# A gated recurrence over 512 steps: weights loaded by partition quarters over two queues, and the total of x placed behind the candidate's product

**Trace summary.** The page is one execution under the profiler, slowest core; times in us unless marked ns, Lnnn a source line. Parts: engine busy times, 40 slices in busy tenths (PEclk is TensorE's granted clock), DMA queues, the critical chain, the costliest instruction groups (busy, mean ns, idle before and its releaser), DMA issues.

```text
span 2289.4 us, 238869 instructions
## 1 busy us (share of the span) xinstructions
PE 2185.6 (95%) x107827; PEld 1801.9 (79%) x107827; DVE 1751.5 (77%) x8225; ACT 1325.9 (58%) x4623; POOL 689.5 (30%) x1546
## 2 busy tenths in 40 slices
PE   0289999999999999999999999999999999999999
PEld 0178888888888888888888888888888888888888
DVE  2368878777777787777777777778777777787777
ACT  1156666566566665666656656666566666665664
POOL 0023333333333333333333333333333333333332
PEclk9999999999999999999999999999999999999999
DMA  2301011011111101101101101110110110110100
GB/s 100 108 20 37 19 37 37 19 37 37 26 30 37 36 20 37 37 19 37 37 19 38 37 22 34 37 32 24 37 37 19 37 37 19 37 38 19 37 19 19
DMA packets 144705, 78.19 MB, mean 34 GB/s; under 512 B 8356, under 2 KB 139940, under 8 KB 144548
## 3 DMA queue, kind: packets, MB, share of 16 engines
q1 hardware_dynamic: 144548, 76.84, 13.0%
HBM read 43.25 MB, written 33.55 MB: 34 GB/s over the span
## 4 chain that ended last, share of the span: by engine, by line
PE 95%; SPq 4%; DMA 0%; issue 0%; ACT 0%
PE p_bank L275 44%; PE c_bank L265 20%; PE banks L302 16%; PE banks L311 15%; SPq L153 3%; SPq L148 1%; DMA x_nat<-in_x_dram 0%; SPq L163 0%; PE p_bank L284 0%; SPq L159 0%; ACT x_abs L381 0%
## 5 line engine op out<-in xcount | busy, mean ns | idle before, releaser
L275 PE MATMUL p_bank<-w_hi,x_t 128*32 128x384 f16 x16480 | 1187.8, 326 | 0.0
L275 PE MATMUL p_bank<-w_lo,x_t 128*32 128x384 f16 x8240 | 703.8, 326 | 0.0
L275 PEld LDWEIGHTS p_bank<-w_hi,x_t 128*32 128x32 f16 x16480 | 462.9, 97 | 157.5 <-issue 2.6
L265 PEld LDWEIGHTS c_bank<-u,reset_t 128*32 128x32 f32 x32768 | 487.3, 110 | 91.5 <-DVE reset_t L629 72.5
L265 PE MATMUL c_bank<-u,reset_t 128*32 128x64 f32 x32768 | 549.9, 219 | 3.4 <-issue 3.4
L236 POOL TENSOR_TENSOR result<-x_nat,state 128x128 f32<-128x128 f32 x512 | 234.0, 457 | 998.5 <-DVE h_lo L601 996.8
L422 ACT ACTIVATE gate_r<-banks,gates_down 128x64 f32<-128x64 f32 x1024 | 265.6, 310 | 372.6 <-PE banks L302 343.3
L222 POOL TENSOR_TENSOR kept<-keep,state 128x128 f32<-128x128 f32 x512 | 237.2, 463 | 555.5 <-ACT keep L425 555.5
L431 ACT ACTIVATE gate_c<-c_bank 128x64 f32<-128x64 f32 x1024 | 228.3, 223 | 295.7 <-PE c_bank L265 295.5
L627 DVE TENSOR_TENSOR reset<-gate_r,state 128x64 f32<-128x64 f32 x1024 | 208.6, 204 | 205.6 <-ACT gate_r L422 198.1
L418 ACT ACTIVATE h_hi<-h_t 128x64 f16<-128x64 f32 x1024 | 260.9, 255 | 146.3 <-DVE h_t L659 78.4
(11 more groups left out here) (68 smaller groups left out, 2749.8 us busy)
## 6 DMA issues: line engine op xcount, KB each, us to landing
x_nat<-in_x_dram SPq DMA_DIRECT2D x256, 128.0 KB, 3.0
out_dram<-result SPq DMA_DIRECT2D x252, 128.0 KB, 2.8
w_stage<-in_L_cond_W_r_dram SPq DMA_DIRECT2D x4, 256.0 KB
w_stage<-in_L_cond_W_z_dram SPq DMA_DIRECT2D x4, 256.0 KB
w_stage<-in_L_cond_W_dram SPq DMA_DIRECT2D x4, 256.0 KB
u<-in_L_cond_U_z_dram SPq DMA_DIRECT2D x4, 256.0 KB
u<-in_L_cond_U_r_dram SPq DMA_DIRECT2D x4, 256.0 KB
c_w<-in_L_cond_C_r_dram SPq DMA_DIRECT2D x4, 256.0 KB
```

The costliest lines, as they stand in the source:

```text
L265: last = nc.tensor.matmul(c_bank[part(j), a, 0:N // HALVES], reset_t[:, part(q)], u[:, C, q, half_cols(j, a)], start=False, stop=q == Q - ...
L275: last = nc.tensor.matmul(p_bank[k][part(j), 0:G * N], x_t[:, c, part(q), a], w[b][:, :, q, cols(j)], start=f == 0, stop=f == GROUPS - 1, ...
```

**Old kernel.**

- time, median of 3: 2290.5 us (2290.14 to 2290.77)
- profiled execution: 2291.26 us, span 2289.4 us
- PE busy: 2185.6 us, 95%
- PEld busy: 1801.9 us, 79%
- DVE busy: 1751.5 us, 77%
- ACT busy: 1325.9 us, 58%
- POOL busy: 689.5 us, 30%
- DMA: 78.19 MB, mean 34 GB/s

**Reference program.**

```
vz, vr, vh = cond @ C_z + b_z, cond @ C_r + b_r, cond @ C + b
xz, xr, xh = x @ W_z, x @ W_r, x @ W            # each (32, 512, 512)
for t in range(512):
    z  = sigmoid(xz[:, t] + h @ U_z + vz)
    r  = sigmoid(xr[:, t] + h @ U_r + vr)
    hh = tanh(xh[:, t] + (r * h) @ U + vh)
    h  = (1 - z) * h + z * hh
    out[:, t] = x[:, t] + h
```

**Change tried.**

`load_weights` takes the issuing queue. A transfer is now one partition quarter (32 partitions with four rows of 2 KB each, 256 KB), where it was one group q over all 128 partitions (256 KB, one row of 2 KB in each). SyncE issues quarters 0 and 2, ScalarE quarters 1 and 3; ScalarE issues the W, U_z and U_r parts before its first work on x, and the C and U parts before its conversions of weights. In the steps that have it, `total_x` moves from ahead of the projection's first three groups to behind the candidate's product, and since the projection has by then begun its bank with the start flag, the total is formed without it.

```diff
+    BY_QUEUE = {nc.sync.engine: (0, 2), nc.scalar.engine: (1, 3)}
...
+        def load_weights(queue, tile, source, done):
+            rows = source.rearrange("(j q s) e -> j s q e", j=J, q=Q)
+            for p in BY_QUEUE[queue.engine]:
+                queue.dma_start(tile[part(p)], rows[p]).then_inc(done, 16)
...
-            def load_weights(tile, source, done):
-                rows = source.rearrange("(j q s) e -> q j s e", j=J, q=Q)
-                for q in range(Q):
-                    sp.dma_start(tile[:, q], rows[q]).then_inc(done, 16)
-
-            load_weights(w_stage[:, R], W_r, s_w_in[R])
-            load_weights(w_stage[:, Z], W_z, s_w_in[Z])
+            load_weights(sp, w_stage[:, R], W_r, s_w_in[R])
+            load_weights(sp, w_stage[:, Z], W_z, s_w_in[Z])
             load_x(0, 0)
-            load_weights(w_stage[:, C], W_h, s_w_in[C])
+            load_weights(sp, w_stage[:, C], W_h, s_w_in[C])
...
-            def total(out, ones, of):
+            def total(out, ones, of, first=True):
                 for n, column in enumerate(of):
                     for j in range(J):
-                        last = nc.tensor.matmul(out[part(j)], ones[:], column, start=n == 0, stop=n == len(of) - 1,
+                        last = nc.tensor.matmul(out[part(j)], ones[:], column, start=first and n == 0, stop=n == len(of) - 1,
                                                 skip_group_check=True)
...
                 pe.wait_ge(c_seeded, now)
-                if c == TOTAL_STEP:
-                    total_x(TOTAL_STEP % 2, 0, 0, pe.snap(m + (tt // SET + 3)))
                 pe.wait_ge(x_t_ready, pe.snap(s + 3))
                 project(k, (c + 2) % SET, 0, BEFORE_C)
                 candidate_product([(reset_t_ready, a) for a in halves])
+                if c == TOTAL_STEP:
+                    total_x(TOTAL_STEP % 2, 0, 0, pe.snap(m + (tt // SET + 3)), False)
                 project(k, (c + 2) % SET, BEFORE_C, GROUPS)
...
+            load_weights(act, w_stage[:, R], W_r, s_w_in[R])
+            load_weights(act, w_stage[:, Z], W_z, s_w_in[Z])
+            load_weights(act, w_stage[:, C], W_h, s_w_in[C])
+            load_weights(act, u[:, Z], U_z, s_u_in[Z])
+            load_weights(act, u[:, R], U_r, s_u_in[R])
             act.wait_ge(x_in[0], 16 * J)
             sum_x(0, 1)
             act.wait_ge(x_summed, 1)
             sum_x(1, 2)
+            for g, c in enumerate((C_r, C_z, C_h)):
+                load_weights(act, c_w[:, g], c, s_c_in[g])
+            load_weights(act, u[:, C], U_h, s_u_in[C])
```

More of the change, by code:

```diff
@@ L148, in load_x @@
                     sp.dma_start(x_nat[j][part(p)], x_rows[n, p]).then_inc(x_in[j], 16)
-            def load_weights(tile, source, done):
-                rows = source.rearrange("(j q s) e -> q j s e", j=J, q=Q)
-                for q in range(Q):
-                    sp.dma_start(tile[:, q], rows[q]).then_inc(done, 16)
-            load_weights(w_stage[:, R], W_r, s_w_in[R])
-            load_weights(w_stage[:, Z], W_z, s_w_in[Z])
+            load_weights(sp, w_stage[:, R], W_r, s_w_in[R])
+            load_weights(sp, w_stage[:, Z], W_z, s_w_in[Z])
             load_x(0, 0)
-            load_weights(w_stage[:, C], W_h, s_w_in[C])
+            load_weights(sp, w_stage[:, C], W_h, s_w_in[C])
             sp.dma_start(cond_nat[:], cond.rearrange("b (j e) -> j b e", j=J)).then_inc(s_cond_in, 16)
-            load_weights(u[:, Z], U_z, s_u_in[Z])
-            load_weights(u[:, R], U_r, s_u_in[R])
+            load_weights(sp, u[:, Z], U_z, s_u_in[Z])
+            load_weights(sp, u[:, R], U_r, s_u_in[R])
             for g, b in enumerate((b_r, b_z, b_h)):
@@ L164, in _ @@
             for g, c in enumerate((C_r, C_z, C_h)):
-                load_weights(c_w[:, g], c, s_c_in[g])
-            load_weights(u[:, C], U_h, s_u_in[C])
+                load_weights(sp, c_w[:, g], c, s_c_in[g])
+            load_weights(sp, u[:, C], U_h, s_u_in[C])
             for n in range(1, BUFS):
@@ L289, in clear_bits, with total_x @@
                 nc.tensor.matmul(cells, zeros[:, 0:P], zeros[:, 0:N], start=True, stop=True).then_inc(s_bits, 1)
-            def total_x(k, c, of, sets):
+            def total_x(k, c, of, sets, first=True):
                 pe.wait_ge(x_summed, sets)
-                total(p_bank[k][:, G * N + c:G * N + c + 1], row_sum, [x_sum[:, of:of + 1]]).then_inc(x_totaled, 1)
+                total(p_bank[k][:, G * N + c:G * N + c + 1], row_sum, [x_sum[:, of:of + 1]], first).then_inc(x_totaled, 1)
             def reset_product(out, halves):
```

**Outcome.** New time over old: 0.9762, so faster.

| | before | after |
|---|---|---|
| time, median | 2290.64 us | 2236.49 us (2234.19 to 2236.95) |
| ratio, with its 95% interval | | 0.9762 (0.9745 to 0.9779) |
| profiled execution, span | 2289.4 us | 2232.4 us |
| PE busy | 2185.6 us | 2179.1 us |
| DVE busy | 1751.5 us | 1751.8 us |

The kernel became 54.2 us faster. The work of the engines is the same to a few microseconds; what shrank is the time in which TensorE had nothing to do. The profiled execution was the fastest of its four, so its span gained a little more, 57.0 us.

What follows compares the result with a forecast made beforehand. The prediction took TensorE, busy throughout the loop, as the bound, with its start set by the loads: 2180.3 us behind the load stage plus a start at 51 us gave 2231 us, range 2221 to 2247.

Steps and rivals of the forecast that it cites:

- What bounds the kernel: Whole span: TensorE never pauses from 144 us to the end; only its start, set by the load stage, can move.
- The form spreads the transfers: Load stage: a copy's engines divide both sides' slowest dimension, 4 for the old source pattern, 16 for the new.
- The rate: Load stage: 9.4 MB of weights and 1.3 MB of others end at 69 us at 156 GB/s, 41 us at 264.
- The start of the loop: Behind the load stage: the loop was expected to start at 51 us, against 110.2 us of load stage before.
- ScalarE's issues: Ahead of ScalarE's conversions: 18 loads at 0.7 us each, 2.4 us when the queue is full; 12 us, mostly hidden.
- The moved total: In TensorE's steps with the total: at most 0.05 us in each of 128 places, 6 us; counted as 0.
- strongest way to a slower kernel: Load stage stays at 99 GB/s, ScalarE blocked to about 85 us; loop starts at 116 us, 2296 us; chance slower 0.02.

**Why the prediction was right, and where its terms were off.**

**The main cause.** The kernel is 54.2 us faster, and 51.2 us of that come from the loads: the weights are now loaded in a form that keeps all sixteen DMA engines busy instead of about a quarter of them, so TensorE's first step starts at 62.5 us and not at 113.8 us. The rest comes from the moved total, which gave 5.6 us when it was moved alone. With the loads changed and the total left in its place the kernel took 2239.93 us against 2291.12 us, 51.2 us less. It is the form and not the second queue: quarters on one queue took 2238.79 us, at 201 to 218 GB/s and a DMA share of 1.0; the old form on two queues took 2287.13 us, at 99 to 100 GB/s and a share of 0.26 to 0.27, like the kernel before.

**What bounds the kernel: right for the 51 us, not for the rest.** The prediction held that the loop never lets TensorE pause and that only its start can move. For the large part the traces agree: before and after, TensorE is busy in all of the loop beyond the first steps (2145.00 of 2145.00 us from 144 us on before, 2122.00 of 2122.00 us from 110 us on after). But 5.6 of the 57.0 us of the traced executions were gained behind the start, as told below.

**The form spreads the transfers: right.** The prediction read this from the share of 0.26 at 99 GB/s. The two runs just named, quarters on one queue and the old form on two, show it. The rule that the prediction drew on says that the engines used are the largest number up to 16 that divides both sides' slowest dimension; it stands in the Trainium skill, "DMA: Bandwidth & Descriptors", section "Why a DMA increments its semaphore by 16 and not by 1"; the prediction named "Queues, rings and completion order", which points there. The shares of 0.26 with a source pattern that begins with 4, and of 1.0 with one that begins with 32, agree. The two forms also differ in the partitions that a transfer writes, 128 against 32, and no run separates that from the first dimension.

**The rate: right, near the middle of its bounds.** The bounds were 156 GB/s and 264 GB/s, the second by dividing the rate of the x loads by their share. Measured were 207 to 228 GB/s at full share. Dividing by the share overstates: at a share of 0.26 the engines moved 99 GB/s, 99/(16 x 0.26) = 24 GB/s for one that is always busy, and at 1.08 they moved 220, or 220/(16 x 1.08) = 13, so a busy engine is not one at its own peak. By the Trainium skill, "SBUF — State Buffer", section "Door 1: The DMA port swizzle", 32 partitions reach only 8 of 16 ports, for some 218 GB/s; the 201 to 218 GB/s of one queue agree. The 228 GB/s of the changed kernel between 14 and 28 us lie a little above. Two queues on quarters that by that page use different ports ran at 256 GB/s for 13 us only and then at 206 and 203, and the kernel took 2237.39 us, no less than the changed kernel; what capped the rate then stays open.

**The start of the loop: the step that was mis-sized.** The prediction put the start at 51 us, where the like event had been at 110.2 us, a gain of 59 us. It took the landing of the last needed transfer for the start, since before a block of x had come last and hidden everything else. The landing itself was right: the last C matrix landed at 50.5 us. What was missed came behind it, a chain of TensorE and VectorE that used to run while x was still coming: the product of the condition and the last C matrix, which gives the candidate's constant part (its base); the two conversions, 2.3 us each, by which VectorE forms the low f16 parts of U_r and U_z and which VectorE has placed behind the base; and a gap as VectorE enters its loop. From the landing to the first reset product it took 11.9 us, where before it had been 3.6 us from the like event at 110.2 us. The gap was there before too:

```profile
106.52 0.23 DVE L627 TENSOR_TENSOR reset<-gate_r,state 128x64 f32<-128x64 f32 x1 [3.79 <-issue]
```

```profile
59.98 0.23 DVE L637 TENSOR_TENSOR reset<-gate_r,state 128x64 f32<-128x64 f32 x1 [2.52 <-issue]
```

The first line is of the kernel before, where TensorE still waited for x behind it; the second of the kernel after, where it is on the chain. The first reset product moved by 113.8 - 62.5 = 51.4 us, 8 us less than the 59 that were counted.

**ScalarE's issues: right that they are hidden.** The 18 loads that ScalarE issues were estimated at 12 us, mostly hidden. They took 0.8 to 1.05 us for each matrix's two, 8.5 us in all, and ScalarE's wait in front of its first conversion was 3.1 us. With all quarters on SyncE's queue, so that ScalarE issued none, the kernel was no faster: 2238.79 us.

**The moved total: counted as nothing, and it gives about 5 us.** Once in four steps TensorE sums the row sums of |x|, a product of 0.06 us, and the change puts it behind the candidate's product. The prediction put at most 6 us on it and counted 0. The total alone, moved in the old kernel, took 2285.51 against 2291.12 us, ratio 0.9975 (0.9965 to 0.9984); with the loads already changed, moving it took 2239.93 to 2236.49 us, 3.4 us between two medians measured apart. The prediction argued that TensorE is busy anyway, so order can't matter. But "busy" hides small gaps, as the ends of matmuls are modelled in the profile. With the total ahead of the candidate's product, the distance from one candidate's product to the next is 4.28 us across a total and 4.22 otherwise; with the total behind it, 4.24 and 4.22. As I read the starts, most of the 0.04 us sits in the reset product, whose last pass waits for the second half of h_lo, the low f16 part of the state. The kernel after, TensorE, in a step that no total precedes:

```profile
1213.93 0.29 PE L303 MATMUL banks<-ur_lo,h_hi 128*32 128x128 f16 x8
1214.06 0.30 PE L303 MATMUL banks<-ur_hi,h_lo 128*32 128x128 f16 x8
1214.18 0.40 PE L312 MATMUL banks<-uz_hi,h_hi 128*32 128x128 f16 x16
```

and in the step behind a total:

```profile
1218.20 0.29 PE L303 MATMUL banks<-ur_lo,h_hi 128*32 128x128 f16 x8
1218.31 0.29 PE L303 MATMUL banks<-ur_hi,h_lo 128*32 128x128 f16 x8
1218.42 0.29 PE L312 MATMUL banks<-uz_hi,h_hi 128*32 128x128 f16 x8
```

The passes start 0.13 and 0.12 us apart in the first and 0.11 in the second: the total, done while the state was being formed, has taken up the wait. A matching sign are the waits of TensorE's weight loads for h_hi, the high part, between 200 and 2200 us (us in total, times, longest), first of the kernel before, then of the kernel with the loads alone changed, then of the kernel after:

```profile
PEld banks L302 <- ACT h_hi L418: 17.4, 114, 0.2
```

```profile
PEld banks L303 <- ACT h_hi L428: 18.7, 115, 0.3
```

```profile
PEld banks L303 <- ACT h_hi L428: 1.8, 8, 0.2
```

They go with the place of the total and not with the loads. A set of four steps shrank from 16.93 to 16.90 us with the old loads and from 16.95 to 16.90 us with the new ones, which is 4 to 6 us over 127 sets. That the total fills a wait is read from the traces; it was not taken away by itself in a run. The place matters more than that: with the total three groups of the projection later, ScalarE waits 0.30 us for it before it can sum |x| again and then make h_hi, and the kernel took 2265.07 us, 28.6 us more than with the total right behind the candidate's product.

**The sum.** 2231 us was forecast and 2236.5 us measured. Between the traced executions, 8 us too much were counted for the start and 5.6 us too little behind it; the two errors have opposite signs, and that they nearly cancel is luck. The remaining 3 us lie between the traces and the medians, above all in that the traced execution of the kernel after took 2234.19 us, 2.3 us under its median. The prediction's strongest way to a slower kernel was that the new form stays at 99 GB/s while ScalarE, held by its full queue, begins its conversions late, for 2296 us. The old form on two queues is that case: ScalarE was held to 70.8 us, yet the first reset product came only 1.1 us later than where all loads were SyncE's, and the kernel took 2287.13 us, 1.6 us more than with the total alone moved.

**What to carry to other kernels.**

Read the DMA share beside the rate: a load stage at a share near 0.25 and a low rate has most of its engines idle, and the form of the transfer is to be looked at before a second queue, and in it first the outermost dimension of both sides, which here went from 4 to 32 on the source's side. When transfers stop being the last to arrive, size what was hidden behind them; the new start is the landing plus the serial work that follows. An instruction of a few hundredths of a microsecond on an always busy engine still has a best place, and a consumer that waits for it on another engine (here ScalarE's next sum) decides how late that may be.

**What the hardware showed that was not expected.**

- A second queue in the old form added nothing: 99 to 100 GB/s at a share of 0.26 to 0.27 from two queues, as from one.
- Engines at a share of 1.08 moved 220 GB/s, 13 GB/s for each that is always busy, where a share of 0.26 had moved 99, 24 each.
- The first issues of 256 KB took 0.7 us each in the old form and 0.45 us in the new one, in which SyncE issued its first eight transfers, 1.5 MB, in 3.9 us. Later ones took SyncE 2.4 us each in the old form and up to 3.4 us in the new one (two of C_r in 6.83 us), while ScalarE's stayed near 0.5 us in the new form.
- VectorE lost 2.5 to 3.8 us on entering its loop, in every kernel run here.
- TensorE's granted clock fell to its lower level, 1.2 GHz, near the start of the loop, in both kernels. Before, TensorE sat idle for 8.7 us until x came, and then ran the last projection ahead of the loop at 0.50. After, the same projection ran at 1.00 and off the chain of waits; TensorE was idle for 3.4 us behind it, and the clock was low in the first step instead (0.59 between 64 and 68 us). Busy times by stretch around that projection, first before, then after:

```profile
109.90:114.00 4.10, 4.08 (x64) 2.71 (x68) 0.64 (x3) 1.01 (x4) 0.45 (x1) 0.50 0.27 55
```

```profile
56.80:58.80 2.00, 1.98 (x56) 1.66 (x56) 0.67 (x1) 0.72 (x2) 1.41 (x2) 1.00 0.26 55
```
